# The first normalisation root moved from GpSimd to ScalarE and VectorE, with three fewer warming products

## The diff under test

The first group's root is taken by ScalarE (square root of variance plus epsilon, as soon as the variance is there) and VectorE (reciprocal); the other groups' roots stay on GpSimd. ScalarE calls Sqrt once on one element before it, and Exp once on one element in step (-1, 2). Seven warming products in place of ten come before the first transposes.

```diff
-WARM_UP = 10
+WARM_UP = 7
...
@@ scalar
+            act.wait_ge(const_ready, 2)
+            act.activation(primed[:, 0:1], eps[:, 0:1], ACT.Sqrt)
+
+            act.wait_ge(var_ready, 1)
+            act.activation(varp[:, 0, :], moments[:, 0, :, 1], ACT.Sqrt, bias=eps[:, 0:1]).then_inc(scaled_ready, 1)
             split_self(0)
-            act.wait_ge(const_ready, 2)
...
-                    if late(v) and s == 2 and f is not None:
+                    if (v, s) == (-1, 2) or late(v) and s == 2 and f is not None:
                         act.activation(primed[:, 0:1], eps[:, 0:1], ACT.Exp)
...
@@ vector, norm_rows
                 dve.wait_ge(var_ready, m + 1)
+                if m == 0:
+                    dve.wait_ge(scaled_ready, 1)
+                    dve.reciprocal(rstd[:, 0, :], varp[:, 0, :]).then_inc(rstd_ready, 1)
                 dve.wait_ge(rstd_ready, m + 1)
...
@@ gpsimd
-                    if (v, s) in STATS_AT:
+                    if STATS_AT.get((v, s), 0) > 0:
                         root(STATS_AT[(v, s)])
```

## The program it belongs to

```python
def layer_norm(x, g, b):
    mu = jnp.mean(x, axis=-1, keepdims=True)
    var = jnp.var(x, axis=-1, keepdims=True)
    return (x - mu) * jax.lax.rsqrt(var + EPS) * g + b

x = cross_attention(layer_norm(x, ln1_g, ln1_b), layer_norm(x, ln1_g, ln1_b), wq1, wk1, wv1, wo1, bo1) + x
x = cross_attention(layer_norm(x, ln2_g, ln2_b), context, wq2, wk2, wv2, wo2, bo2) + x
x = geglu_ffn(layer_norm(x, ln3_g, ln3_b), w_geglu, b_geglu, w_ffout, b_ffout) + x
# then the last attention: softmax(Q K^T / sqrt(128)) V Wo + x, and its norm
```

## Where the time went without the edit

| | |
|---|---|
| time, median of 3 runs | 228.25 us (228.23 to 228.72) |
| profiled execution's own time | 228.3 us |
| span of the profiled execution, slowest core (core 0) | 226.3 us |
| spans of cores 0 to 7 | 226.3, 226.0, 226.1, 226.1, 225.5, 225.7, 226.2, 226.2 us |
| TensorE busy | 219.0 us, 97% |
| VectorE, ScalarE, GpSimd busy | 171.7 us (76%), 163.5 us (72%), 87.0 us (38%) |
| chain that ended last | TensorE 93%, VectorE 3%, ScalarE 1% |
| table loads of ScalarE | 9, of 1283 ns each |
| first scores begin, cores 0 to 7 | 14.96, 14.73, 14.74, 14.90, 14.24, 14.29, 15.02, 14.97 us |

### Its profile

One profiled execution on the slowest core, in us unless ns is written; L12 is line 12 of the kernel. 1 busy time (PEld: TensorE's weight loads), 2 busy tenths in 40 slices (PEclk: granted clock), 3 DMA queues, 4 the chain that ended last, 5 costly groups with the idle time before them and its releaser, 6 DMA issues.

```text
span 226.2 us, 8763 instructions; the slowest of 8 cores (225.5 to 226.3 us)
## 1 busy us (share of the span) xinstructions
PE 219.0 (97%) x3804; PEld 202.2 (89%) x3804; DVE 171.7 (76%) x358; ACT 163.5 (72%) x292; POOL 87.0 (38%) x94
## 2 busy tenths in 40 slices
PE   7999999999999999999999999999999999999990
PEld 7888999999998999999899899899999989888780
DVE  2768798789969768947976983889688377858885
ACT  3547988688779677687857886599759919839581
POOL 2027458456545440924333240416046033013352
PEclk9999999999999999999999999999999999999999
DMA  5760740233310320000000000000000000000001
GB/s 148 176 199 5 176 130 6 47 130 109 98 46 4 109 82 0 3 3 4 4 3 3 0 3 3 3 3 0 3 3 4 0 3 1 3 0 3 26 26 46
DMA packets 5767, 9.15 MB, mean 40 GB/s; under 512 B 1473, under 2 KB 3521, under 8 KB 5730
## 3 DMA queue, kind: packets, MB, share of 16 engines
q1 hardware_dynamic: 5730, 8.60, 13.7%
HBM read 8.07 MB, written 0.52 MB: 38 GB/s over the span
## 4 chain that ended last, share of the span: by engine, by line
PE 93%; DVE 3%; ACT 1%; issue 1%; POOLq 0%; POOL 0%; DVEq 0%; ACTq 0%
PE ps_ring L273 13%; PE ps_ring L274 12%; PE ps_ring L275 12%; PE ps_o L738 8%; PE ps_ring L707 8%; PE ps_s L681 7%; PE ps_ring L777 7%; PE ps_ring L597 4%; PE ps_ring L780 3%; PE ps_s L696 3%; PE ps_o L758 3%; PE ps_ring L634 3%; PE ps_o L538 2%; PE ps_ring L572 2%; PE ps_ring L553 2%; PE ps_ring L560 2%
## 5 line engine op out<-in xcount | busy, mean ns | idle before, releaser
L1335 POOL TENSOR_TENSOR prob<-prob,ssum 128x1024 f32<-128x1024 f32 (+1 forms) x24 | 38.8, 1618 | 84.7 <-DVE ssum L1220 84.7
L904 ACT ACTIVATE qk<-ps_ring 128x512 f32<-128x512 f32 (+1 forms) x78 | 46.1, 596 | 17.6 <-PE ps_ring L275 13.0
L904 ACT ACTIVATE vt<-ps_ring 128x512 f32<-128x512 f32 x48 | 28.7, 601 | 16.1 <-PE ps_ring L275 14.2
L1218 DVE TENSOR_REDUCE ssum<-prob 128x16 f32<-128x1024 f32 (+1 forms) x24 | 24.8, 1035 | 5.1 <-ACT prob L935 4.9
L935 ACT ACTIVATE prob<-prob 128x1024 f32<-128x1024 f32 (+1 forms) x24 | 22.0, 916 | 9.2 <-DVE prob L1213 9.2
L1213 DVE TENSOR_TENSOR prob<-ps_s,smax 128x1024 f32<-128x1024 f32 (+1 forms) x24 | 25.1, 1045 | 0.7
L1206 DVE TENSOR_REDUCE smax<-ps_s 128x16 f32<-128x1024 f32 (+1 forms) x24 | 24.8, 1033 | 1.1 <-PE ps_s L681 0.4
L707 PE MATMUL ps_ring<-ident,prob 128*128 128x128 f32 x160 | 21.4, 273 | 0.0
L1110 DVE TENSOR_TENSOR ot_lo<-ps_o,ot_hi 128x512 fp32r<-128x512 f32 x32 | 20.4, 679 | 1.4 <-ACT ot_hi L904 1.3
L904 ACT ACTIVATE ot_hi<-ps_o 128x512 fp32r<-128x512 f32 x32 | 17.4, 599 | 3.9 <-PE ps_o L738 3.7
L738 PEld LDWEIGHTS ps_o<-pt,vt 64*64 64x64 f32 x1024 | 16.4, 134 | 3.7 <-issue 2.7
(11 more groups left out here) (162 smaller groups left out, 598.6 us busy)
## 6 DMA issues: line engine op xcount, KB each, us to landing
wo_raw<-in_wo SPq DMA_DIRECT2D x2, 512.0 KB, 6.0
raw_a<-in_wqk SPq DMA_DIRECT2D x3, 256.0 KB, 5.2
raw_a<-in_wv SPq DMA_DIRECT2D x1, 512.0 KB, 5.5
raw_b<-in_wq SPq DMA_DIRECT2D x1, 512.0 KB, 6.9
raw_a<-in_wq SPq DMA_DIRECT2D x1, 512.0 KB, 3.4
raw_b<-in_w_geglu SPq DMA_DIRECT2D x1, 512.0 KB, 4.4
raw_b<-in_wo SPq DMA_DIRECT2D x1, 512.0 KB, 5.5
kt<-in_ctx SPq DMA_DIRECT2D x1, 384.0 KB, 3.5
```

The source lines that it names most:

```text
L904: return act.activation(dst, src, ACT.Copy)
L1218: dve.tensor_reduce(total, p, AX_X, ALU.add).then_inc(sum_done, 1)
L1335: pool.tensor_tensor(p, p, ssum[:, u % 2, 0:a.heads].unsqueeze(2).to_broadcast([P, a.heads, SEQ]), ALU.mult).then_inc(prob_ready, 1)
```

## On the chip

The kernel needs nearly the same time, 0.38% more.

| | before | after |
|---|---|---|
| time, median of 9 runs each | 228.35 us (228.22 to 228.72) | 229.08 us (228.64 to 229.80) |
| ratio | | 1.0038, 95% interval 1.0029 to 1.0046 |
| profiled execution: time, span of the slowest core | 228.3, 226.3 us | 229.54, 227.4 us |
| spans of cores 0 to 7 | see above | 227.4, 226.3, 227.3, 225.2, 226.1, 225.4, 226.1, 225.3 us |
| first scores begin, cores 0 to 7 | see above | 14.39, 14.40, 14.61, 13.89, 13.92, 13.78, 14.00, 13.95 us |

In a few executions, of the kernel before too, cores ran at a lower granted clock and the time was over 10% longer; medians and ratios leave these out. The changed kernel is slower by 0.38%, although every core of its profile begins its first scores earlier than 14.7 us (before: 14.24 to 15.02). Three cores finish about a microsecond earlier than before's slowest (225.2 to 225.4 us), two finish a microsecond later.

The account below looks back on a forecast made before the run. The prediction took the kernel as bound by TensorE, busy for 97% of the span. From 228.25 us it took 0.1 us for the slowest core's earlier query start and "a little": 228.1 us, between 227.6 and 228.7.

Parts of the forecast that it names:

- after that start nothing absorbs a shift, so what counts is when the slowest core's first query product begins: Ahead of TensorE's steady work: the slowest core's first query product goes from 7.7 to about 7.6 us, 0.1 us of gain.
- The root's shorter path: Before the rows' scaling on core 0: ScalarE root and VectorE reciprocal make the wait 0.65 us instead of 1.26.
- Start of core 0's queries: After the eight filling passes, ending about 0.6 us earlier: core 0 could start its queries at about 7.1 instead of 7.71.
- A core with a late weight chunk stays at about 7.6 us: Core 3's query start at 7.60 us: it waits for the first weight chunk, landing at 6.19, not the root; nothing moves.
- The extra table load: Between the fifth and seventh query chunks' copies: 1.28 us, where ScalarE waits 1.21 us; costs at most 0.1 to 0.2.
- The clock as the way to a slower end: Gap before transposes delays TensorE's clock rise, first query products at half speed: 1.5 us more, 229.7; slower by over 0.2%: 0.16.

## Afterwards

### Why the prediction was wrong

The forecast was 228.1 us, within 0.2% of before, and the kernel took 229.08 us, 0.38% slower.

- **What decided the time.** Three warming products less are twelve instructions less in TensorE's stream (each product is two passes, each pass a weight load and a matmul). The stream is fetched in blocks of 16 KB during the run, so every block's border moves by twelve instructions against the work: 0.7 us at the place that matters. One block that began at 76.8 to 78.2 us before, within 1.2 us of the first packet of a weight load of 1 MB, now comes due 0.7 us later against that load and begins only with its last packets; on the five cores that stop it lands at 81.5 to 82.9 us, and TensorE, out of instructions, stops in the middle of 64 equal score products for 0.35 to 1.44 us. The slowest core went from 226.3 to 227.4 us that way, although it was 0.57 us ahead when it reached that place. With seven warming products of 192 columns, as long in time as ten but as few in instructions, the kernel took 1.0040 times before (1.0027 to 1.0054), as the change did (1.0038); with ten products it took 1.0004 (0.9989 to 1.0019) and no core stopped; with half of the load issued later the stop was gone on all eight cores.
- **The step that failed** is "after that start nothing absorbs a shift, so what counts is when the slowest core's first query product begins". The first half held for a shift of the start: the one core that runs through these scores begins them 1.0 us earlier than before (81.22 against 82.23) and ends 0.9 us earlier (225.2 against 226.1). The second half took the stages behind the start for unchanged, since no line of theirs was edited. In their place, the runs show a wait of TensorE for its own instructions at 82 us, which cost the slowest core 1.7 us: it was 0.57 us ahead at the first of these scores and 1.17 us behind at the product after the last. The page of before lists 30 instruction transfers in its table of queues, and the prediction didn't ask which of them run beside a weight load.
- **The root's shorter path**, estimated at 0.65 us for the scaling's wait: right, 0.63 in place of 1.26. The rows' scaling came 0.38 us earlier on core 0, as the input landed 0.25 us later in that execution; over the eight cores it begins at 4.33 to 4.55 us in place of 4.88 to 5.33.
- **Start of core 0's queries** at about 7.1 us, as the filling passes would end there: 7.08, but by luck. The eight filling passes took 1.10 us in place of 1.58 and ended at 6.77; the first query product then waited 0.3 us for the weights, whose first chunk had landed at 5.65.
- **A core with a late weight chunk stays at about 7.6 us**: the mechanism is right. A core that waits for the chunk starts 1.43 us after it lands: 6.17 and 7.60 before, 5.65 and 7.08 on core 0 after, and in a repetition of the change 6.08 and 7.51. In the first profile of the change no chunk came later than 5.65, so no core started later than 7.13.
- **The extra table load**, 1.28 us, at most 0.2 us of cost: right. It fits between two copies, and the root's move with ten products kept took 1.0004 times before (0.9989 to 1.0019).
- **The clock as the way to a slower end**: a real mechanism, named with 229.7 us, but not the main one in the changed kernel: on none of the sixteen cores in its two profiles did the query products stay at half rate. It appears as soon as TensorE idles a little longer before the transposes: after 0.66 us idle on one core (three tiny products added to the change), after 1.07 us on a core with the root on GpSimd and seven products; both began their first scores at 16.3 to 16.5 us in place of 15.0 at most, about as much later as the 1.5 us forecast. In the changed kernel's profiles that idle time was at most 0.49 us. It isn't a sharp border: with the old root and seven products, two of the eight cores idled for 0.91 and 1.19 us and began their scores at 14.5 and 14.7 us all the same. The Trainium skill, "TensorE: Matmul & The Clock Gate", section "What's actually happening", states that the throttled state is the default and that activity releases it; the traces agree, with warming passes that start 0.21 us apart at first and about half that later.
- **What stays open.** With the stream padded back to its old length by tiny products the block came in time, but the kernel still took 1.0053 times before, by the core at half rate. So each of the two effects of the three missing products is enough for a loss, and how often the second one strikes the unaltered change isn't settled: a repetition of it measured 1.0069 (1.0042 to 1.0097), with cores up to 229.6 us in executions that have no trace. A late block at another place is possible there too: with half of the load issued later, one core stopped for 2.55 us at 28 us, under an earlier load. A kernel with both effects taken away and the short warming kept wasn't tried.

### What to carry to other kernels

The number of instructions ahead of a stage is part of its timing: when a busy engine's stream gets longer or shorter, look in the DMA view for its 16 KB instruction transfers beside large loads, and look for "issue" waits inside a burst of equal instructions. Warming products shouldn't be cut to fit the typical core; the slowest of eight decides, and its input may land some tenths of a microsecond later. When an added saving brings nothing, test its parts alone: here the root's move was harmless, and the cut that came with it lost the time.

### What the runs showed of the hardware

- An instruction block waits behind a kernel's own loads. With 1 MB of weights in flight from about 76 or 78 us on it began to come at 78.9 to 83.3 us with a short stream (76.2 to 79.3 with a stream as long as before), and on two cores of another run at 27 to 28 us under an earlier load, where TensorE stopped for up to 2.55 us.
- From the end of such a transfer to the next product 1.3 to 1.5 us pass, on each of the five cores that stopped.
- TensorE's rate rises at a different time on each core. Before, with ten warming products, the starts of its passes went from 0.21 to about half that at 4.5 us on two cores and at 6.2 to 7.6 us on the other six, still ahead of their first query products.
- The column of the granted clock doesn't show the half rate at the start. On core 1 with the tiny products, whose query products start 0.21 us apart from 8 to 10 us and 0.12 from 11 us, it reads 1.00 throughout (columns: stretch, length, TensorE busy and matmuls, granted clock, DMA share, GB/s):

```profile
8.00:10.00 2.00, 2.00 (x11) 1.00 0.37 83
11.00:12.00 1.00, 1.00 (x9) 1.00 0.78 66
```
